# Opening the second expert loop with half-batch tiles, and routing in two halves

### What is the reference?

```python
x = x + 0.5 * ffn(layernorm(x))      # first expert stage
x = x + attention(layernorm(x))      # linear attention, 16 heads, both batches
x = x + 0.5 * ffn(layernorm(x))      # second expert stage, same weights

def ffn(x):                          # top 4 of 32 experts for every row
    w, sel = routing(x, gate_w)      # softmax weights of the 4, normalised
    large = moe(x, Wg, Wu, Wd, ...)  # 32 experts, hidden size 96
    small = moe(x, cWg, cWu, cWd, ...)  # 16 chunks, hidden size 128; experts 2c, 2c+1 share chunk c
    return large + 0.05 * small
```

### What was edited?

Two things, and what they need.

**Tiles of two experts.** Experts 0 to 19 are "paired". In the second stage a paired expert's slots are not one tile: tile 2c holds, in its two halves of 64 rows, ranks 0 to 63 of experts 2c and 2c+1, tile 2c+1 their next 64 each. Rows of batch 1 get ranks from 64 on at least, so that the ten tiles 0, 2, .. 18 hold rows of batch 0 alone. The second loop runs these ten first, then experts 20 to 31, then tiles 1, 3, .. 19, with quads at positions 16, 22, 28, 33 (as before). Own products of a paired tile are done in two column groups of 64 rows, the chunk's in one of 128, and `down` does the chunk's first. Counted from the reference's choices on its inputs, the second stage fills 15 grains before and 16 after, four quads either way; no expert's count lies where one more row would make a seventeenth grain.

**Routing in halves.** Batch 0's route is made inside attention: logits by pairs of row tiles in units 21 and 23, members in 24, ranks and places in 25, slots in 27, one-hots in 28 and 29, ids in 30 (16 matmuls on PE). Batch 1's is made inside the second loop's steps 1 to 8, each piece on DVE behind the product of a tile, while ACT takes over DVE's copies (L956, L962, L963 of before) for the first tiles. `keep_busy` goes from the second routing. The softmax weights (`exponents`, `weights`) are made behind the last tile. In each attention unit the copy of the first state goes from DVE (L1048) to ACT (`keep_state`). SP reloads expert chunks 0 and 1 at unit 16, 2 to 4 after the last projection, the rest after the last output, each with its own semaphore. PE does rows_T(0) and up(0) ahead of the last output.

The core of the diff:

```diff
+PAIRED = 20
+SEQ = [..., [2 * c for c in range(PAIRS)] + list(range(PAIRED, E)) + [2 * c + 1 for c in range(PAIRS)]]
+        MEMBER_AT, RANK_AT, PICK_AT, HOT_AT, ID_AT = [H + a for a in (8, 9, 11, 12, 14)]
 # SP
+                if n == H:
+                    sp.wait_ge(proj_mm, order.index(("q", H - 1)) + 1)
+                    for c in range(2):
+                        reload_chunk(c)
...
-            for c in range(NCH):
-                sp.dma_start(w_exp_sb[...], w_exp[...]).then_inc(w_reloaded, 16)
+            sp.wait_ge(proj_mm, len(order))
+            for c in range(2, 5):
+                reload_chunk(c)
+            sp.wait_ge(wo_mm, UNITS)
+            for c in range(5, NCH):
+                reload_chunk(c)
 # POOL, gather(t)
+                if l == 1 and t == PAIRS:
+                    pool.wait_ge(ids_ready, 3)
+                if l == 1 and t == 2:
+                    pool.wait_ge(masked, UNITS)
 # ACT
+        def keep_state(act_e, n):
+            act_e.wait_ge(state_mm, n + 1)
+            nc.scalar.activation(state[:, 0:DH], st_ps[:, 0:DH], ACT.Copy).then_inc(state_copied, 1)
+            def second_tiles():
+                rows_copied(act_e, l, 0)
+                for i in range(SB, TT):
+                    residual_out(act_e, i)
+                rows_copied(act_e, l, 1)
+                for i in range(SB, TT):
+                    root(act_e, 2, i)
+                silu(0)
+                rows_copied(act_e, l, 2)
+                silu(1)
+                for i in range(SB, TT):
+                    transposed(act_e, 2, i, second_xT_ps[i - SB], i // 2 * 2 + 2)
+                for t in range(2, MIN_TILES):
+                    if t + 1 < PAIRS:
+                        hidden_copied(act_e, l, t - 2)
+                        rows_copied(act_e, l, t + 1)
+                    if t >= 3:
+                        results_out(t - 3)
+                    silu(t)
 # DVE
+            def second_tiles():
+                dest_of_half(dve, link, 0)
+                for i in range(SB, TT):
+                    row_stats(dve, link, i, 2)
+                for i in range(SB, TT):
+                    normalise(dve, 2, i)
+                for t in range(MIN_TILES):
+                    if t >= 1:
+                        product(t - 1)
+                    if t + 1 >= PAIRS:
+                        hidden_in(t - 2)
+                        if t + 1 < MIN_TILES:
+                            rows_in(t + 1)
+                    if t >= 1:
+                        second_route(t - 1)
 # PE
-                for rows, _, _, down_e, down_c in row_groups(t):
-                    nc.tensor.matmul(y_ps[s][rows, 0:D], actT[s][0:MI, 0, rows], down_e, start=True, stop=False)
...
+                for rows, _, down_c in chunk_groups(t):
+                    nc.tensor.matmul(y_ps[s][rows, 0:D], actT[s][:, 1, rows], down_c, start=True, stop=False, skip_group_check=True)
+                for rows, _, down_e in own_groups(t):
+                    ins = nc.tensor.matmul(y_ps[s][rows, 0:D], actT[s][0:MI, 0, rows], down_e, start=False, stop=True, skip_group_check=True)
+            def second_tiles():
+                rows_T(pe, 1, 0)
+                up(0)
+                last_output()
+                rows_T(pe, 1, 1)
+                up(1)
+                rows_T(pe, 1, 2)
+                for i in range(SB, TT):
+                    transpose_tile(pe, 2, i, second_xT_ps[i - SB])
+                for t in range(2, MIN_TILES):
+                    if t == 3:
+                        for i in range(SB, TT):
+                            logits(pe, 1, i, TT)
+                    if t == 4:
+                        half_ranks(pe, 1)
+                    if t == 7:
+                        half_id_matmuls(pe, 1)
+                        grain_row(pe, 1)
+                    act_T(t - 2)
+                    if t + 1 < MIN_TILES:
+                        rows_T(pe, 1, t + 1)
+                    if t >= 3:
+                        down(t - 3)
+                    up(t)
```

More of the change, by code:

```diff
@@ L531, in tiles @@
                 for t in range(a, b):
+                    before = l == 1 and t == PAIRS
+                    if before:
+                        scatter(t - LAG)
                     gather(t)
-                    if t >= LAG:
+                    if t >= LAG and not before:
                         scatter(t - LAG)
@@ L726, in results_out, with first_tiles @@
                 nc.scalar.activation(y_sb[y], y_ps[s][:, 0:D], ACT.Copy).then_inc(y_copied, 1)
-            def tiles(a, b):
-                for t in range(a, b):
+            def first_tiles():
+                for t in range(MIN_TILES):
                     silu(t)
@@ L883, in route_dve, with first_route @@
+        def first_route(dve, tick, link):
+            dve.wait_ge(const_in, 16 * N_CONST)
+            link(nc.vector.tensor_copy(tok16[:], tok1))
+            for i in range(TT):
+                top_values(dve, 0, i, i + 1)
+                if i > 0:
+                    top_index(dve, 0, i - 1)
                 if i == TT - 2:
-                    members(dve, link, l, first, TT - 2)
-            top_index(dve, l, TT - 1)
-            members(dve, link, l, TT - 2, TT).then_inc(member_ready, 1)
+                    members(dve, link, 0, TT - 2)
+            top_index(dve, 0, TT - 1)
+            members(dve, link, TT - 2, TT).then_inc(member_ready, 1)
@@ L938, in route_dve, with weights @@
+        def weights(dve, link, l):
             dve.wait_ge(exp_ready, l + 1)
@@ L1520, in _constants @@
     iota16 = np.tile(np.arange(P)[None, :, None], (P, 1, TT)).astype(np.float16)
-    return dict(decay=decay, key_decay=key_decay, cos=cos, sin=sin, ident=ident, tri=tri, iotas=iotas, iota16=iota16)
+    e = np.arange(E)
+    paired = e < PAIRED
+    first = np.where(paired, (e - e % 2) * P + e % 2 * HALF_ROWS, e * P)
+    second = np.where(paired, P - HALF_ROWS, 0)
+    quad = E * P - P - first - second
+    least = np.where(paired, HALF_ROWS / P, 0.0)
+    places = np.tile(np.stack([first, second, quad, least])[None], (P, 1, 1)).astype(f)
+    return dict(places=places, decay=decay, key_decay=key_decay, cos=cos, sin=sin, ident=ident, tri=tri, iotas=iotas, iota16=iota16,
+                iota16_half=np.ascontiguousarray(iota16[:, :, 0:SB]))
 def kernel(L0_attn_x, L0_attn_wq, L0_attn_wk, L0_attn_wv, L0_attn_wo, L0_ffn_gate_w, L0_ffn_Wg, L0_ffn_Wu, L0_ffn_Wd,
```

635 lines of the change are left out of this document (428 added, 207 removed).

### Where does the old version spend its time?

How to read it: one execution, slowest core, us unless ns; L and a number is a source line. 1 busy time by engine, 2 the same in 40 slices (tenths; PEclk the granted TensorE clock), 3 DMA queues, 4 the chain that set the end, 5 groups by cost and what they waited for, 6 DMA issues and landing times.

```text
span 560.4 us, 10737 instructions
## 1 busy us (share of the span) xinstructions
PE 523.7 (93%) x3624; PEld 460.5 (82%) x3624; DVE 334.1 (60%) x940; ACT 162.6 (29%) x439; POOL 282.0 (50%) x301
## 2 busy tenths in 40 slices
PE   8789999999699999899999999999878899999977
PEld 7778888787568989799989988889867788788756
DVE  6854444444247989887667868677685444444432
ACT  4202222222234333434343333333220222222210
POOL 0045666663344766667555645455104566666420
PEclk9879999999889999999999999999997999999999
DMA  7989999777361331212121222221296522776637
GB/s 216 323 234 320 345 363 308 243 225 242 134 227 49 102 104 54 65 57 86 50 75 55 83 60 70 64 58 47 70 362 215 178 92 95 256 260 226 215 121 297
DMA packets 55233, 93.09 MB, mean 166 GB/s; under 512 B 7424, under 2 KB 37888, under 8 KB 55168
## 3 DMA queue, kind: packets, MB, share of 16 engines
q1 hardware_dynamic: 45952, 71.29, 39.2%
q0 software_dynamic: 6912, 18.88, 10.0%
q10 hardware_dynamic: 2304, 2.10, 1.1%
HBM read 79.67 MB, written 12.58 MB: 165 GB/s over the span
## 4 chain that ended last, share of the span: by engine, by line
PE 75%; DVE 9%; DMA 7%; issue 6%; POOL 2%; ACT 1%; SPq 0%; POOLq 0%; DVEq 0%
PE bank L1255 10%; PE bank L1357 9%; PE bank L1250 8%; PE bank L1411 7%; PE bank L1274 5%; PE bank L1276 5%; PE bank L1393 5%; PE bank L1368 4%; PE bank L1399 3%; PE bank L1379 3%; PE bank L1222 3%; PE bank L1139 2%; DMA decay_all<-xn_dram,ids 2%; PE bank L1125 2%; DMA shared<-z_dram 2%
## 5 line engine op out<-in xcount | busy, mean ns | idle before, releaser
L517 POOL DMA_INDIRECT decay_all<-xn_dram,ids x72 | 69.6, 966 | 109.9 <-PE bank L1222 40.2
L526 POOL DMA_INDIRECT z_dram<-probs_all,dest x72 | 70.2, 975 | 39.4 <-ACT probs_all L726 21.7
L962 DVE COPY wkv_sb<-bank 96x128 f32<-96x128 f32 x72 | 20.6, 287 | 93.1 <-PE bank L1265 93.1
L587 POOL TENSOR_TENSOR shared<-shared 128x512 f32<-128x512 f32 x39 | 50.2, 1286 | 42.9 <-DVE shared L1033 42.9
L718 ACT ACTIVATE rot<-bank 128x224 f32<-128x224 f32 x72 | 25.7, 357 | 140.8 <-PE bank L1255 140.8
L1255 PE MATMUL bank<-w_ch_sb,oT_all 128*128 128x256 f32 x256 | 65.7, 379 | 0.0
L1357 PE MATMUL bank<-split_sb 128*128 128x512 f32 x240 | 64.4, 404 | 0.3 <-POOL split_sb L559 0.3
L1411 PE MATMUL bank<-split_sb 128*128 128x256 f32 x384 | 53.5, 288 | 2.5 <-DVE split_sb L1056 2.3
L1250 PE MATMUL bank<-w_exp_sb,oT_all 128*128 128x192 f32 x256 | 52.6, 328 | 2.3 <-issue 1.2
L1411 PEld LDWEIGHTS bank<-split_sb 128*128 128x128 f32 x384 | 47.8, 190 | 3.2 <-issue 1.7
L1255 PEld LDWEIGHTS bank<-w_ch_sb,oT_all 128*128 128x128 f32 x256 | 46.9, 190 | 3.3
(11 more groups left out here) (167 smaller groups left out, 1032.7 us busy)
## 6 DMA issues: line engine op xcount, KB each, us to landing
shared<-w_up_piece SPq DMA_DIRECT2D x32, 448.0 KB, 5.3
w_exp_sb<-w_exp SPq DMA_DIRECT2D x32, 384.0 KB, 8.0
shared<-w_down_piece SPq DMA_DIRECT2D x32, 256.0 KB, 4.5
w_ch_sb<-w_ch SPq DMA_DIRECT2D x16, 384.0 KB, 5.9
shared<-z_dram SPq DMA_DIRECT2D x8, 512.0 KB, 6.1
wq_all<-wq SPq DMA_DIRECT2D x32, 128.0 KB, 2.1
decay_all<-decay SPq DMA_DIRECT2D x32, 128.0 KB, 2.2
wo_all<-wo SPq DMA_DIRECT2D x32, 128.0 KB, 2.1
```

Source lines behind the costliest of these rows:

```text
L517: pool.indirect_dma_start(out=xg[s], out_offset=None, in_=xn_dram[l][:, :], in_offset=bass.IndirectOffsetOnAxis(ap=ids[:, SEQ[t]:SEQ[t] + ...
L526: pool.indirect_dma_start(out=z_dram[l][:, :], out_offset=bass.IndirectOffsetOnAxis(ap=dest[:, SEQ[t]:SEQ[t] + 1], axis=0), in_=y_sb[s], i ...
L587: nc.gpsimd.tensor_tensor(dst, rope_a[r % 2], rope_b[r % 2], ALU.add).then_inc(roped, 1)
```

### How long did it take before?

| | us |
|---|---|
| median of 3 runs | 561.89 |
| lowest, highest | 561.28, 562.34 |
| span of the profiled execution | 560.4 |
| PE busy in it | 523.7 (93%) |
| DVE, ACT, POOL busy | 334.1, 162.6, 282.0 |

### What was predicted before the run?

PE, busy nearly everywhere, was taken to lose about 28 us behind attention to routing, ids and first gathers. Terms: -18.7 (attention's +1.5 included) + 2.5 + 0.2 = -16.0, from 561.9 to 545.9 us; range 540 to 553.

### What happened to the run time?

The edit saved 2.4% of the run time.

The changed kernel took 548.91 us in the median of 6 runs (547.99 to 552.36); before took 562.12 beside it (6 runs). The ratio is 0.976, 95% interval 0.973 to 0.979: faster, by 13.2 us, where 16.0 were forecast (545.9, range 540 to 553). The profiled execution has a span of 550.5 us, 9.9 under the 560.4 of before. So two things are to be explained: where the gain came from, and why that execution shows 6 us less of it than forecast.

A forecast was written before the change was run, and what follows sets the result against it.

The forecast's parts named there:

- The hole: Between attention's last output and tile 9's chunk product: 55.6 us, about 28 winnable; chunk product 18.7 earlier, attention's 1.5 included.
- Ids, 2.4 each: 16 fp16 id matmuls on PE, in attention's unit 30 and before the second loop's step 7: 2.4 us each time, uncovered.
- Attention, +1.5: Batch 0's route inside attention: savings and costs on PE and DVE sum to 1.5 us more.
- DVE's pieces: Batch 1's routing in the second loop: places 2.7, slots 2.4, one-hots 1.5 twice; a step takes the longer of tile and piece.
- Rival 2: DVE holds the tiles back, each routing piece taking half as long again: +7, 553 us; chance 0.15.
- the 0.4 of waiting in steps 4 to 6: Second loop's opening: these steps end at 421.9, 425.2 and 428.2 us, with 0.4 us of waiting in all.
- The margin of gather(10): Second loop: tile 10's gather lands about 436 us, is wanted at 437.2, so it is hidden by 1 us.
- Paired tiles, 0.25: Twenty second-loop tiles with own products in two column groups: 0.25 us more each, +2.5 for the last ten.
- Behind, +0.2: Behind the tiles: later quad weights cost 0.2 us; the exponents' table and softmax weights cost 0.
- Ahead of attention, 0: Stretch up to attention's first projection: no change in time forecast.
- The signs it named: Right: tile 9's chunk product at 439 +- 3, paired tiles 3.05 to 3.1; wrong: attention's last products later than 403, among others.
- rival 3: The granted clock falls while PE waits in the loop's opening, sign 0.5 between 405 and 430: 3.4 us, 549.3; chance 0.12 alone.

The follow-up runs named there:

- a_again: The changed kernel timed and profiled once more without an edit: 548.58 us, ratio 0.976 to before; profiled span 545.7 us.
- e4_logits_behind: Against the changed kernel, the two logits groups in attention's units 21 and 23 put behind the unit's products, not ahead: 545.93 us.
- e8_route_late: Against the changed kernel, all pieces of batch 1's route on PE and DVE come one tile later: 552.31 us, ratio 0.984 to before.
- e1_one_group: Against the changed kernel, each paired tile computed as one group of 128 rows with the first expert's weights only: 542.85 us.
- e2_pad12: Against the changed kernel, twelve never-executed matmuls of ones added in the deepest branch behind the first loop, shifting later code: 544.2 us.

### Why was the prediction right, and what was mis-sized?

- **The hole.** Right, and by its own steps. Counted from the end of unit 31's products (405.2 here, 400.6 in the forecast): turn of tile 0 +0.9 (forecast +0.7), first SiLU +9.5 (+9.6), up(2) +11.0 (+10.9), end of the logits +14.4 (+14.6), tile 9's chunk product +37.2 (+38.5). The gain of this stretch is 21.6 us here and 22.1 in `a_again`, 20.2 forecast.
- **Ids, 2.4 each.** Too dear. Sixteen matmuls took 1.16 us (1.0 from start to start) in attention and in the loop, where the earlier trace rows had 2.39. The elements of both operands lie 16 bytes apart in the matmuls of that row and 8 in these; whether that or something else makes the difference was not tried. It is not the clock. Over the earlier trace rows it was not at full to the end, as the prediction had it, but fell to 0.50 at 29.23 us; the next 16 matmuls of that routing, all at 0.50, took 2.39 again. It is 1.4 us, twice, and most of the 1.4 to 1.9 by which the opening beat its forecast.
- **Attention, +1.5.** +0.82 in `a_again`, after the 1.4 that the ids give back. The waits at the logits of units 21 and 23 are 1.42 and 1.37 where 0.7 and 0.5 were taken; `e4_logits_behind` shows them to be on the path. The fall of the clock inside attention, in some executions, was not foreseen.
- **DVE's pieces.** They never held a tile: places of batch 1 run 423.36 to 425.84, 2.5 us (forecast 2.7), and slots 426.24 to 428.46, 2.2 (2.4). Rival 2 falls, and the 0.4 of waiting in steps 4 to 6 with it. The margin of gather(10) was real and small: 1 us by the forecast, less than a step by `e8_route_late`.
- **Paired tiles, 0.25.** The term that was mis-sized most: 0.35. The step took the row of a quad's up, in which one stretch of narrow groups stands among whole tiles, and that was the right count of stretches. But a stretch of groups of 64 costs 0.35 where those of groups of 32 cost 0.27 and 0.23; why was not tried. On the tiles from 12 on this is 0.9 us more, and another 1.1 lies in the steps of tiles 9 to 12, where the downs of the opening's last paired tiles still run, which the term did not count. Together +4.5 for +2.5.
- **Behind, +0.2.** +1.02 and +1.36. The loop's last two downs are paired tiles' and have no up to adjoin; from the last chunk product to the residual matmuls it takes 526.84 - 521.96 = 4.88 us, 4.18 in before: 0.70, two stretches of 0.35 (4.19 in `e1_one_group`). The remaining 0.3 to 0.7 were not traced. The exponents' table and the softmax weights cost nothing, as said: the spread weights end at 533.9, the first sum waits for its results until 536.17.
- **Ahead of attention, 0.** The term that was missing: +3.65 and +0.72. The forecast took code up to there as unchanged work and so as unchanged time. The work is unchanged; the code behind the jump lies elsewhere in its 256 instructions, and `e2_pad12` shows the second stop to cost the kernel 4.4 us. That is not what the stretch lost against before, because before was not free of loss either. With first stops of the same length (3.94 and 4.00 us) and no second one, `e2_pad12` reaches the first projection at 162.62, before at 165.19, and the granted clock differs: it comes back from 0.50 at 153.57 in the one, at 158.94 in the other, and at 161.83 in the changed kernel. Windows, before and then `e2_pad12`:

```profile
154.00:158.00 4.00, 4.00 (x11) 3.11 (x11) 1.09 (x3) 0.22 (x1) 1.41 (x2) 0.50 0.98 360
```

```profile
154.00:158.00 4.00, 3.56 (x16) 2.54 (x15) 2.92 (x9) 0.59 (x2) 0.27 (x1) 1.00 1.00 374
```

How much of the 4.4 is the stop itself and how much the clock was not separated.

- **The signs it named.** Two of them point the wrong way in the profile of the changed kernel: attention's last products end at 405.18, later than the 403 that it called a sign of being wrong, and tile 9's chunk product starts at 442.39, outside 439 +- 3. In `a_again` they stand at 400.62 and 437.25, so what moved them is what varies between executions ahead of the loop, not batch 0's route. Of rival 3, the clock stays at 1.00 from 405 to 430; it falls in attention instead.

The mechanism was right, and the number in part by luck. Against `a_again`, the opening was forecast too cautiously by 1.9 us; the paired tiles (2.0), the end (1.2) and the stretch ahead of attention (0.7) were too cheap, and attention 0.7 too dear. Without the second stop the same forecast would have erred the other way: the median's 13.2 and the 4.4 make 17.6, against 16.0.

### What carries over to other kernels?

Count the stretches of narrow matmul groups among whole ones, not the groups, and put the narrow ones of neighbouring products side by side. Where PE stops on "issue" a few instructions behind a jump and beside heavy loads, look at the profile's instruction queue, and shift the code before you look for a cause in the data flow; a comparison of two kernels may contain such a stop by chance of layout. A matmul that waits for a copy belongs behind the next piece of work that doesn't.

### What did the runs show of the hardware?

- Code that is never executed changed the time by 4.4 us: PE stopped for 2.7 to 5.1 us where a piece of 256 instructions ended just behind a jump, with the DMA share at 1.00 (152 to 156 us of the changed kernel). Four instructions more moved the stop two MATMUL records up, 252 more moved it two down. PE went on 1.3 to 1.6 us behind a 16 KB packet of the instruction queue, in all nine profiles.
- A stretch of column groups of 64 among whole tiles costs 0.35 us, so 0.17 on average for each of its two passages (steps of 2.82, 3.17, 3.51 us for none, one and two stretches).
- Sixteen fp16 id matmuls took 1.16 us with operands 8 bytes apart, 2.39 with 16, the latter at a granted clock of 0.50 as with most of them at 1.00; the cause was not isolated.
